# Attention scores in quarters of the TensorE array, row maxima over blocks of 64 queries

## The edit

- `max_tile`: heads of index `h` 0 and 1 go to partitions 0 to 63 and 64 to 127 of the result, so that a product uses a quarter of the array (64 rows, 64 columns). Queries go in blocks of 64 instead of 128: block `m` meets `64 * (m + 1)` keys. Five tiles hold blocks 7; 6 and 0; 5 and 1; 4 and 2; 3.
- `row_max`: one reduction per block, eight in a group instead of seven.
- `exp_tile`: each product of 64 rows and 128 columns becomes two of 64 rows and 64 columns.
- `transpose_shift`: six products instead of two transposes, result 96 rows of 64 fp32 instead of 48 rows of 128 bf16. It moves from behind the first piece of `values` to behind tile 3 of the scores and the third tile of maxima, and its bank in the ring moves with it.
- The copy of the first half's sums moves from ACT to DVE.
- Waits of `exp_tile` and `max_tile` on PE are now `wait_apart`, with one more wait on a semaphore that has long been met.
- POOL's preparation of the mask constants gets shorter.

```diff
+M_PARTS = 8
+MT_ROWS = ROW_TILES * SHIFTS * 2 * M_PARTS
+M_HELD = ((7,), (6, 0), (5, 1), (4, 2), (3,))
...
         def max_blocks(t):
-            if t < 2:
-                return [(0, t, 3)]
-            if t < 4:
-                return [(0, t - 2, 2), (384, t - 2, 0)]
-            return [(0, 0, 1), (256, 1, 1)]
+            return [(sum(HALF * (n + 1) for n in M_HELD[t][:at_]), m) for at_, m in enumerate(M_HELD[t])]
...
-                if k_ == 2:
+                if k_ == 3:
                     ITEMS.append(("shift", g_, 0))
...
             def shift_rows(b, g):
-                    sp.dma_start(QA[first:first + SHIFTS, g % NG, :, :].rearrange("a h (i q) -> a (h i) q", q=P),
-                                 mT[24 * r:24 * r + 24, g % 2, :]).then_inc(shift_in[g % 2], 16)
+                    sp.dma_start(QA[first:first + SHIFTS, g % NG, :, :].rearrange("a h (m q) -> a (h m) q", q=HALF),
+                                 mT[MT_ROWS // 2 * r:MT_ROWS // 2 * (r + 1), g % 2, :]).then_inc(shift_in[g % 2], 16)
...
-                if g == 2 and exists(b, g) and (not isinstance(b, int) or 0 <= b < B - 1):
-                    copy_o(b, 0)
...
                 top, src = rmax[:, g % 2, :, :], src or m_ps[(M_TILES * g + t) % 2]
+                for col, m in max_blocks(t):
+                    last = nc.vector.tensor_reduce(top[:, :, m], src[:, :, col:col + HALF * (m + 1)], AX.X, ALU.max)
...
+            def copy_first_half(b):
+                wait(dve, pv_done, b * (4 * NG) + 8)
+                wait(dve, staged, b * 32)
+                if isinstance(b, int) and b == 0:
+                    dve.wait_ge(last_roped, 1)
+                nc.vector.tensor_copy(OS[:, :], bank[O_BANK][:, :]).then_inc(o_first, 1)
...
+                if g == 2 and exists(b, g):
+                    if not later and b == B - 1:
+                        copy_late_quarter(2)
+                    copy_first_half(b)
...
             def exp_tile(b, g, k):
-                wait_free(pe, b, "exp", g, k)
+                wait_free(pe, b, "exp", g, k, apart=True)
...
                     at_row = HALF * (h % 2)
-                    last = nc.tensor.matmul(at("exp", g, k)[:, col:col + S - P * j],
-                                            KA[at_row:at_row + rows, g, h // 2, P * j:P * (j + 1)],
-                                            QA[at_row:at_row + rows, g, h // 2, P * j:S],
-                                            start=True, stop=True)
+                    for f in range(2):
+                        key = P * j + HALF * f
+                        last = nc.tensor.matmul(at("exp", g, k)[HALF * f:HALF * (f + 1), col:col + S - P * j],
+                                                KA[at_row:at_row + rows, g, h // 2, key:key + HALF],
+                                                QA[at_row:at_row + rows, g, h // 2, P * j:S],
+                                                start=True, stop=True)
...
             def max_tile(b, g, t, dst=None):
-                wait(pe, red_done, n - 1 if dst is None else n)
+                wait_apart(pe, red_done, n - 1 if dst is None else n, idf_in, 16)
...
+                quarters = [(r, h, slice(HALF * r, HALF * (r + 1)), slice(HALF * h, HALF * (h + 1)))
+                            for h in range(2) for r in range(ROW_TILES)]
+                for r, h, rows, half in quarters:
+                    out = diagonals(dst[half, r, :], t)
+                    nc.tensor.matmul(out, pick[rows, h, :], fall[rows, 0:out.shape[1], :], start=True,
+                                     stop=False, skip_group_check=True)
+                for col, m in max_blocks(t):
+                    for r, h, rows, half in quarters:
+                        last = nc.tensor.matmul(dst[half, r, col:col + HALF * (m + 1)],
+                                                QA[HALF * r:HALF * r + ROWS, slot, h, HALF * m:HALF * (m + 1)],
+                                                KA[HALF * r:HALF * r + ROWS, slot, h, 0:HALF * (m + 1)],
                                                 start=False, stop=True, skip_group_check=True)
...
             def transpose_shift(b, g, dst):
-                for c in range(2):
-                    last = nc.tensor.transpose(dst[32 * c:32 * c + 32, 0:P // 2].bitcast(bf16),
-                                               msp[:, 32 * c:32 * c + 32], idh[:, :])
+                for h in range(2):
+                    for c in range(0, MT_ROWS, 32):
+                        first = M_PARTS * (1 - h) + c
+                        last = nc.tensor.matmul(dst[c:c + 32, 0:HALF], msp[:, first:first + 32],
+                                                idh[:, HALF * h:HALF * (h + 1)], start=(h == 0), stop=(h == 1))
...
                 values(b, g - 1, 0)
-                if exists(b, g + 1):
-                    wait_free(pe, b, "shift", g)
-                    transpose_shift(b, g + 1, at("shift", g))
                 exp_tile(b, g, 3)
                 max_tile(b, g + 2, 2)
+                if exists(b, g + 1):
+                    wait_free(pe, b, "shift", g)
+                    transpose_shift(b, g + 1, at("shift", g))
                 exp_tile(b, g, 4)
```

More of the change, by code:

```diff
@@ L25 @@
 M_TILES = 5
+M_PARTS = 8
+MT_ROWS = ROW_TILES * SHIFTS * 2 * M_PARTS
+M_HELD = ((7,), (6, 0), (5, 1), (4, 2), (3,))
 RING = 3
 O_BANK = 7
-PREPARED = 12
+PREPARED = 8
 EARLY = {3: (0, 1, 2), 4: (3, 4), 5: (5, 6, 7), 6: (8, 9)}
@@ L116, in attn_ffn_block @@
         QA, KA = (QK[:, side, :, :, :] for side in range(2))
-        pick, fall = sb("pick", [P, 2, P], bf16), sb("fall", [P, 2, HALF], bf16)
+        pick, fall = sb("pick", [P, 2, HALF], bf16), sb("fall", [P, 2, HALF], bf16)
         PT = sb("PT", [P, 2, GH, 1280])
         Vb = sb("Vb", [P, TB, 2, GH, 2, 32])
-        rmax, rmid = sb("rmax", [P, 2, ROW_TILES, 2, TB]), sb("rmid", [P, GH * TB])
-        msp, mT = sb("msp", [P, P], bf16), sb("mT", [3 * GH * TB, 2, P], bf16)
+        rmax, rmid = sb("rmax", [P, 2, ROW_TILES, M_PARTS]), sb("rmid", [P, ROW_TILES * M_PARTS])
+        msp, mT = sb("msp", [P, MT_ROWS + M_PARTS], bf16), sb("mT", [MT_ROWS, 2, HALF], bf16)
         rl = sb("rl", [P, TB, 8])
@@ L174, in attn_ffn_block @@
         o_tile, sums_turned, norm_tile = sem("o_tile"), sem("sums_turned"), sem("norm_tile")
-        o_last, s_late = sem("o_last"), sem("s_late")
+        o_first, s_late = sem("o_first"), sem("s_late")
         sg_last, last_ready = sem("sg_last"), sem("last_ready")
@@ L203, in max_blocks @@
         def max_blocks(t):
-            if t < 2:
-                return [(0, t, 3)]
-            if t < 4:
-                return [(0, t - 2, 2), (384, t - 2, 0)]
-            return [(0, 0, 1), (256, 1, 1)]
-        def diagonals(bank_, t):
[L213 to L217, removed]
+            return [(sum(HALF * (n + 1) for n in M_HELD[t][:at_]), m) for at_, m in enumerate(M_HELD[t])]
+        def diagonals(bank_, t):
+            first = M_HELD[t][0]
+            blocks = bank_.rearrange("p (n k) -> p n k", k=HALF)
+            return blocks[:, first:first + 1, :] if len(M_HELD[t]) == 1 else blocks[:, first:M_PARTS:M_PARTS - 1 - first, :]
         ITEMS = []
@@ L255, in emptied, with wait_free @@
             return s_ready, (b - 2) * TB + PROJ.index((g, k)) + 1
-        def wait_free(eng, b, kind, g, k=0):
+        def wait_free(eng, b, kind, g, k=0, apart=False):
             place = PLACE[(kind, g, k)] - RING
@@ L265, in wait_free @@
                 if there(bb, ITEMS[place_in]):
-                    return wait(eng, *emptied(bb, ITEMS[place_in]))
+                    sem, value = emptied(bb, ITEMS[place_in])
+                    return wait_apart(eng, sem, value, idf_in, 16) if apart else wait(eng, sem, value)
                 place -= RING
@@ L394, in stage_o @@
             def stage_o(b, half):
-                wait_apart(sp, o_copied, b * 2 + half + 1, idf_in, 16)
+                wait_apart(sp, (o_first, o_copied)[half], b + 1, idf_in, 16)
                 wait_apart(sp, moved, b * 32, idf_in, 16)
@@ L451, in _ @@
             low_rows = slice(0, HALF)
[L452 to L455, removed]
+            nc.gpsimd.affine_select(out=pick[low_rows, :, :], in_=pick[low_rows, :, :], compare_op=ALU.not_equal, fill=1.0,
+                                    base=0, pattern=[[0, 2], [-1, HALF]], channel_multiplier=1).then_inc(pool_prep, 1)
             nc.gpsimd.affine_select(out=fall[low_rows, :, :], in_=fall[low_rows, :, :], compare_op=ALU.is_ge, fill=MASKED,
                                     base=0, pattern=[[0, 2], [-1, HALF]], channel_multiplier=1).then_inc(pool_prep, 1)
[L458 to L465, removed]
             for gl in range(2):
@@ L478, in shift_parts @@
                 wait_apart(pool, red_done, b * (M_TILES * NG) + M_TILES * (g + 1), pool_prep, PREPARED)
-                top = rmax[:, g % 2, :, :, :].rearrange("p r h i -> p r (h i)")
+                top = rmax[:, g % 2, :, :]
```

(39 more changed lines are left out.)

## The computation

```python
x = L0_attn_x                                   # (8, 512, 128) fp32
xn = _layernorm(x)
# attention: 16 heads of 8, rope on Q and K, causal
attn = jnp.einsum('bqhd,bkhd->bhqk', Q, K) * scale
attn = jnp.where(causal, attn, -1e9)
attn = jax.nn.softmax(attn, axis=-1)
s = jnp.einsum('bhqk,bkhd->bqhd', attn, V).reshape(B, S, dim) @ w_proj + b_proj
# gate: silu of a 128-384-128 SwiGLU block with integer weights
h = jax.nn.silu(xn @ wg.T) * (xn @ wu.T)
return x + s * silu(h @ wd.T)
```

## Where the time went without the edit

| what | before |
|---|---|
| time, median of 3 (lowest to highest) | 318.45 us (318.37 to 318.99) |
| profiled execution: its own time; its span | 318.96 us; 316.9 us |
| PE busy | 305.2 us (96%), 3463 products |
| DVE busy | 269.2 us (85%), 385 instructions |
| ACT busy | 249.7 us (79%), 503 instructions |
| POOL busy | 192.5 us (61%), 369 instructions |
| granted PE clock over the span | 0.999 |
| chain that ended last, by engine | PE 81%, DVE 5%, SP's queue 5%, issue 3%, DMA 3%, ACT 2% |
| seven exponentials back to back (from 182.35 us) | 3.77 us |

### One profiled run, no edit

The page is one execution under the profiler, slowest core; times in us unless marked ns, Lnnn a source line. Parts: engine busy times, 40 slices in busy tenths (PEclk is TensorE's granted clock), DMA queues, the critical chain, the costliest instruction groups (busy, mean ns, idle before and its releaser), DMA issues.

```text
span 316.9 us, 10650 instructions
## 1 busy us (share of the span) xinstructions
PE 305.2 (96%) x3463; PEld 163.7 (52%) x3463; DVE 269.2 (85%) x385; ACT 249.7 (79%) x503; POOL 192.5 (61%) x369
## 2 busy tenths in 40 slices
PE   5999999999899999999999999999999999999995
PEld 5576567376374645444555445545544545445332
DVE  4989858688887999999999989999999999999314
ACT  2677874555445799999899898999999989999962
POOL 6313462445621289988856865875685685595682
PEclk9999999999999999999999999999999999999999
DMA  7910678617521634553664573464255353351122
GB/s 208 257 36 0 166 181 252 162 39 200 150 51 44 163 100 116 158 131 102 184 162 96 173 204 92 108 183 119 57 151 147 80 152 94 106 164 54 43 68 68
DMA packets 39042, 39.78 MB, mean 126 GB/s; under 512 B 6966, under 2 KB 28902, under 8 KB 39014
## 3 DMA queue, kind: packets, MB, share of 16 engines
q1 hardware_dynamic: 38870, 39.35, 46.8%
q10 hardware_dynamic: 144, 0.07, 0.1%
HBM read 20.43 MB, written 18.58 MB: 123 GB/s over the span
## 4 chain that ended last, share of the span: by engine, by line
PE 81%; DVE 5%; SPq 5%; issue 3%; DMA 3%; ACT 2%; POOL 1%; POOLq 0%; DVEq 0%
PE o_ps L1146 23%; PE bank L1100 13%; PE m_ps L1123 12%; PE m_ps L1119 6%; PE bank L1044 5%; PE m_ps L1063 4%; PE m_ps L1070 4%; SPq L331 2%; PE m_ps L1080 2%; PE o_ps L1070 2%; PE m_ps L1078 2%; PE bank L1087 2%; PE bank L1063 2%; PE bank L1170 2%; DMA QK<-scratch 1%
## 5 line engine op out<-in xcount | busy, mean ns | idle before, releaser
L754 ACT ACTIVATE PT<-bank 128x512 f32<-128x512 f32 x320 | 167.2, 602 | 12.4 <-PE bank L1100 10.7
L519 POOL TENSOR_SCALAR_AFFINE_SELECT PT<-PT 128x512 f32<-128x512 f32 x128 | 79.2, 634 | 41.2 <-ACT PT L754 41.2
L1100 PE MATMUL bank<-QK 51*128 51x384 bf16 (+3 forms) x512 | 97.2, 298 | 1.2 <-ACT PT L754 0.7
L1146 PE MATMUL o_ps<-PT,Vb 128*32 128x512 f32 (+3 forms) x1024 | 88.4, 441 | 0.2 <-issue 0.2
L866 DVE TENSOR_REDUCE rmax<-m_ps 128x2 f32<-128x1024 f32 x64 | 75.6, 1220 | 6.2 <-PE m_ps L1123 5.6
L1123 PE MATMUL m_ps<-QK 48*128 48x384 bf16 (+3 forms) x512 | 75.3, 296 | 0.0
L868 DVE TENSOR_REDUCE rmax<-m_ps 128x2 f32<-128x768 f32 x64 | 61.0, 954 | 5.2 <-PE m_ps L1123 4.7
L1100 PEld LDWEIGHTS bank<-QK 51*128 51x128 bf16 x512 | 39.4, 94 | 36.7 <-ACT PT L754 24.7
L1119 PE MATMUL m_ps<-fall,pick 64*128 64x128 bf16 (+1 forms) x640 | 56.2, 208 | 1.6 <-DVE rmax L866 0.8
L471 POOL TENSOR_TENSOR parts<-rest,parts 128x1024 bf16<-128x1024 f32 (+1 forms) x8 | 19.8, 2472 | 35.2 <-ACT parts L670 35.2
L1119 PEld LDWEIGHTS m_ps<-fall,pick 64*128 64x128 bf16 x640 | 28.3, 94 | 24.2 <-issue 9.4
(11 more groups left out here) (125 smaller groups left out, 387.6 us busy)
## 6 DMA issues: line engine op xcount, KB each, us to landing
QK<-scratch SPq DMA_DIRECT2D x64, 192.0 KB, 3.7
stage<-ropc SPq DMA_DIRECT2D x14, 256.0 KB, 2.0
scratch<-parts SPq DMA_DIRECT2D x8, 384.0 KB, 3.9
scratch<-parts SPq DMA_DIRECT2D x16, 192.0 KB, 3.8
scratch<-parts SPq DMA_DIRECT2D x24, 128.0 KB, 2.5
scratch<-parts SPq DMA_DIRECT2D x8, 256.0 KB, 3.6
FT<-stage SPq DMA_DIRECT2D x7, 256.0 KB, 3.6
SU<-rstage SPq DMA_DIRECT2D x7, 256.0 KB, 3.3
```

Of the source, the lines that this page charges most:

```text
L519: nc.gpsimd.affine_select(out=blk, in_=blk, compare_op=ALU.is_ge, fill=0.0, base=0, pattern=[[0, GH], [1, P]], channel_multiplier=-1).then ...
L754: nc.scalar.activation(dst, src, ACT.Exp, scale=SCALE).then_inc(exp_done, 1)
L1100: last = nc.tensor.matmul(at("exp", g, k)[:, col:col + S - P * j], KA[at_row:at_row + rows, g, h // 2, P * j:P * (j + 1)], QA[at_row:at_ro ...
L1146: last = nc.tensor.matmul(bank[O_BANK][32 * c:32 * c + 32, P * j:S], Vb[:, j, half, c, gl, :], PT[:, gg % 2, c, KEY_COL[j]:KEY_COL[j] + S ...
```

## Measured

Run time went up by 5.2%.

The changed kernel takes 335.06 us (median of 4 runs, 334.94 to 335.6), the kernel before 318.46 us beside it: ratio 1.0521, 95% interval 1.0503 to 1.0539. It is slower by 16.6 us; I had forecast 314 us, range 308.5 to 321.

What follows compares the result with a forecast made beforehand. Three engines were taken as almost equally full, with ACT becoming fullest: a step shrinks from 6.09 to about 5.95 us, 0.14 us in some 30 steps is 4.2 us, plus a few tenths from early maxima, giving 314 us, range 308.5 to 321.

Steps and rivals of the forecast that it cites:

- The shift rows leave later, but had over a microsecond to spare.: Turn of the shift rows, moved later in the attention step: over a microsecond of slack, so no cost from leaving later.
- 0.2 us a step for two changes of shape: PE, around the turn now alone between quarter products: two more changes of array shape, 0.2 us a step.
- 32 more products and 15 more waits have to be issued. PE is level, or slightly better.: PE in each attention step: added issue set against maxima and masks shrinking about 0.3 us; PE level or slightly better.
- If four quarters stream at once.: PE's quarter products: if they stream together, exponents' products cost what they did, maxima and masks shrink by about 0.3 us.
- The rival that the prediction feared most: PE: two quarters of the same rows don't stream together; full serialisation far later than 325 us; slower overall 0.25.
- ACT becomes the fullest, near 5.85 us: ACT in the attention step: from some 6.0 us, losing a 0.61 us copy in four steps, to near 5.85 us.
- a step of 5.95 us: Attention step after the change: ACT's need plus waits, about 5.95 us, 0.14 us less in some 30 steps.
- one step of 6.09 us: Attention step before the change: 6.09 us, from one tile of maxima's first products to the next step's.
- DVE: 0.3 us less.: DVE per step: reductions from 5.8 to 5.35 us, the copy coming over gives 0.15 back; 0.3 us less.
- Changing shape costs about 0.1 us: PE: 512 columns stream in 0.21 us, but V's products start later; each change of array shape about 0.1 us.
- The way to the other side: PE: same-row quarters not streaming together, or issuing holding PE back; 0.25 us more a step, near 325 us; slower 0.25.

## Looking back

### Why the prediction was wrong

I forecast 314 us (range 308.5 to 321); the kernel took 335.06 us, 16.6 us more than before. The main cause is the place of the turn of the shift rows in the ring of three PSUM banks. (The turn is the group of products that transposes the shift rows, with the bank they fill and ACT's copy of it; the tiles are the ten tiles of scores of a step.) With the ring's order "tile 2, turn, tile 3, tile 4, tile 5" tile 5 takes the bank that the turn had. With "tile 2, tile 3, turn, tile 4, tile 5" it takes the bank of tile 3, so it can't start before ACT has exponentiated tile 3, which PE has only just produced behind V's products. In each of 26 steps of the changed kernel tile 5 starts 0.14 us after the end of those exponentials, and 1.20 us behind tile 3; with the turn put back it starts 0.46 us before their end in the mean, and 0.59 us behind tile 3. With products, bank and copy of the turn put back, and all the rest of the change kept, the kernel took 324.73 us beside 319.07: 10.9 of the 16.6 us go back to the turn. With the products put back but the bank and the copy left late, it took 338.73 us beside 319.08, with PE idle 0.49 us ahead of tile 5 for ACT.

Point by point:

- **"The shift rows leave later, but had over a microsecond to spare."** This is the step that failed: it put the later place of the turn at nothing. It looked at the transfer of the turned rows, which was indeed not what cost (tile 0, which needs them, starts 0.31 us behind the first maxima of its step both in the changed kernel and with the turn put back), and not at the bank: moving an item in a ring of three changes which tile waits for which. The only price of the turn in the sum was 0.2 us a step for two changes of shape. Three products of the turn's shape in the late place, added to the kernel with the turn put back, cost 2.5 us in all (327.22 us against 324.73); with the turn itself late, bank and copy too, it is 10.9.
- **"32 more products and 15 more waits have to be issued. PE is level, or slightly better."** The waits were named and then given no price. Put apart alone in the kernel before, they cost 4.3 us (322.81 beside 318.52), about 0.11 us in the mean step. The counts were a little low, too: a step has 36 more products, with the four of the turn (4615 against 3463 in 32 steps), and 17 such waits.
- **"If four quarters stream at once."** They do: four products of 512 columns start together and the next follow after 0.22 us. The rival that the prediction feared most, quarters of the same rows one after another, did not come about. It is another thing to mix them with 64x128 products: with the scores in quarters and the maxima not, and the waits apart, the kernel took 348.92 us, 26.1 more than with the waits apart alone.
- **"ACT becomes the fullest, near 5.85 us", so a step of 5.95 us.** ACT had 32.7 us of idle time ahead of its exponentials, 12.4 before. It was added up as if its tiles always lay ready. What bound the step was PE and ACT handing three banks to and fro, with V's products in between: the mean step went from 6.34 to 6.91 us. I also took one step of 6.09 us for the typical one; over 26 steps the mean was 6.34, as most hold a projection.
- **"DVE: 0.3 us less."** The work did shrink, reductions from 201.7 to 178.8 us busy, with 7 copies of 0.69 us against it in 190 us. It bought nothing that could be seen, though no run took it alone: DVE's idle time ahead of them grew from 11.8 to 30.7 us, spent waiting for PE.
- **"Changing shape costs about 0.1 us."** Right in size: in the kernel with the scores alone in quarters, 0.12 us pass beyond the streaming of 512 columns (0.34 against 0.22 us from start to start) at a change between 64x64 and 64x128.
- **The way to the other side** was named as a quarter microsecond more a step, 325 us, by quarters or by issue. The waits' time of issue was part of it; the larger part, the wait for tile 3's bank, was neither of the two.

What stays open: 5.7 us are left with the turn put back, and 4.3 is what the waits cost alone in the kernel before. The other 1.4 us would be the sum of the quarters' added loads and products, lighter maxima, and the copy on DVE; they weren't taken apart. No run moved the turn's bank without ACT's copy; that it is the bank and not the copy's place is read from the traces, where tile 5 follows the exponentials of tile 3, which ACT does ahead of the copy. The late turn costs 5.9 us with products of 64x128 (324.93 us beside 319.07) and 10.9 us in quarters. Part of the difference stands in the traces: tile 5 starts 0.055 us behind the exponentials where its load carries the wait, and 0.144 us where the wait is an instruction of its own. As an estimate, these 0.09 us in 29 steps are 2.6 of the 5.0 us; the rest wasn't tested.

### What to carry to other kernels

When an item moves in a ring of buffers, write down for each item behind it which one it now waits for, and how long that one takes from its producer to its release: with three banks, moving one item by one place made a tile wait for the tile just two ahead of it. Add up engines only where their work lies ready; here PE and ACT passed three banks to and fro, and 23 us less of reductions on DVE bought nothing that could be seen. And a wait of its own ahead of a product is not free on a PE that is itself the bound, and it hides from the profile whom PE waits for.

### What the runs showed of the hardware

- Four 64x64 products, one in each quarter of the array, start within 0.01 us of one another, and the next four 0.22 us later where each has 512 columns.
- A change between 64x64 and 64x128 products took about as long as one from 64x64 to 128x32: 0.34 us from the start of 512 columns to the next shape, in both cases, in the mean of 26 steps of the kernel with the scores in quarters and the maxima not. Across the first the halves of rows no longer overlap. That kernel took 348.92 us, and the same kernel with no quarters 322.81. With all of these products in quarters the loss is gone (324.73 us with the turn back).
- A semaphore wait in an instruction of its own on PE took 0.076 us from its start to that of the next weight load. Put apart at each wait of these tiles, 17 in a step, the waits cost 4.3 us in a kernel of 318.5. Where such a wait bound PE, the first product started 0.144 us behind the end of what it waited for; with the wait in the weight load it was 0.055 us.
